# Two reordered passes in one kernel: weighings inside the linear part of the first attention, and the turn of the next tokens ahead of the transformer's second scores

## The chip, the cores and the metric

The kernel runs on one core of one Trainium2 chip. The metric is the device time of one execution in microseconds (us). A core has five engines that run their own instruction streams and meet at semaphores: TensorE (PE; its weight loads are shown apart as PEld), VectorE (DVE), ScalarE (ACT), GpSimd (POOL) and SyncE (SP), which here only issues DMAs. TensorE writes to PSUM, which has eight banks of 2 KB in each of 128 partitions; VectorE and ScalarE empty them.

## The reference

Eight sequences of 512 tokens with 128 features go through four stages, each with a layer norm ahead of it and a residual around it:

```python
x = x + attn_a(layernorm(x))   # 16 heads of 64
x = x + ffn(layernorm(x))      # 16 experts, 8 chosen, and a shared one
x = x + attn_b(layernorm(x))   # a transformer of 6 layers
x = x + ffn(layernorm(x))
```

The first attention turns the queries by a state before the softmax. Per head, with chunks of 128 tokens:

```python
SK = cumsum(kk[i] * vk[j], over tokens) + SK_state      # 64 x 64 for every token
y = q @ (SK / (sqrt(sum(SK * SK)) + 1e-8))              # the new query
scores = rotary(y) @ rotary(k).T / sqrt(64)             # causal
out = softmax(scores) @ v
```

A layer of the transformer:

```python
phi(x) = concat(exp(u - nrm), exp(-u - nrm))            # u = x @ omega, 16 features a head
scores = tril(phi(q) @ phi(k).T)                        # linear attention, 16 heads of 8
a = (scores @ v + phi(q) @ kv_before) / (sums + 1e-6)
h1 = layernorm(x + a @ Wo + bo);  x = layernorm(h1 + relu(h1 @ W1 + bf1) @ W2 + bf2)
```

## The kernel before

The first attention (`attention_block`) goes over 8 pairs of heads, and for each over the 8 sequences; one such period is a slot, 64 in all. In a slot one sequence ("in") is projected and goes through the linear part, while the softmax of the one before ("mix") and the output of the one before that ("out") are done. What an engine does in a slot is a list of steps, written out by hand in `AttentionPlan` (lines 204 to 217): SLOT is TensorE's order, ACT, DVE and POOL are those of the others. `pipeline` (line 146) walks through them and calls `body(step, slot, sequence)` for each. No loop is left at run time; the instructions stand in the program one after another.

The steps that matter here, in TensorE's order of before:

- P0, P1, P2, P3 project the tokens (line 457) from x_hi and x_lo, which GpSimd has split off the tokens of the next sequence in its step Xn (lines 400 and 403). P3 also gives k_own, which ScalarE copies (line 678). SP then swaps its rows in pairs by two DMAs (line 354), and GpSimd makes k_sin and the turned keys of it (lines 420 and 424), ahead of Xn in its queue.
- S0 to S3 are the scores of chunk 0 to 3 (lines 599 and 603). VectorE takes the largest (line 798) and the shift (801), ScalarE the exponential (704). T0 to T3 transpose the weights that come out (618) into banks t0 and t1, ScalarE copies them (692), and W0 to W3 are the weighings: the products with the values (632), all into bank z. T3 and W3 of a sequence fall into the next slot.
- St makes the chunks' states (534, 540). Yi and Yj are the two passes inside the chunks (475), each of 32 small matmuls; they add into the same banks, so Yj waits until Yi's last result is written, by the semaphore y_intra, and Ys waits for Yj's. Ys (563) adds the product with the state. From its banks VectorE makes zk (769) and its running sum by a scan (772), and ScalarE y_own (684), which a DMA swaps; of both halves VectorE makes the next query (780 to 784).
- inc (575) waits for the scan and gives the norm, whose root is GpSimd's (428) and whose reciprocal is VectorE's (790).
- In the slot in which the next pair's weights are built, VectorE makes w_hi and w_lo (717, 719) ahead of its part of Ys.

The transformer (`transformer_block`, from line 848) has 6 layers of 8 slots, with lists in `TransformerPlan` (lines 831 to 841). TensorE's steps:

- turn transposes the tokens of "in" (1146); ScalarE copies them to oT (1307). project (1156) makes q and k of it, values (1161) v. ScalarE spreads q and k (1313, 1315), mapq and mapk (1170) multiply by omega, ScalarE takes exponentials (1323, 1330).
- S0 and S1 are the scores of heads 0 to 7 and 8 to 15: 64 matmuls each, of 32 rows (1100), from qz and phi_k into banks s0 to s3. VectorE masks them into "mixed" (1484). A0 and A1 multiply by the values and by the sums of before (1120, 1124): 120 matmuls each. A1 of a sequence comes in the next slot.
- nums (1227) transposes the numerators; VectorE divides (1499 to 1504) and gives att, which the step att (1236) transposes. Wo (1245), the norm on VectorE and GpSimd, h1 (1252), F1 (1258) and F2 (1266) follow. VectorE adds F2's result (1531) before it works on nums.
- first_part (1367) and second_part (1380) normalise the transformer's input on VectorE, sequence by sequence in the first layer, with a power on GpSimd between them (1009).

FILLS says which banks a step fills, in what order; every wait for a bank is counted from it. Banks w0 and w1 are filled in a slot by turn, project, keys, sums, nums, F1 and F2.

Of the kernel before, what the change touches and what calls it, by code (L numbers as in the profile page):

```python
# [198 lines left out]
class AttentionPlan:  # L199
# [3 lines left out]

    SLOT = ("P0 T3 S0 P1 W3 inv P2 S1 L outs T0 P3 weights S2 Xn St T1 Yi Yj Ys S3 W0 T2 inc W1 W2").split()
    LEAD = "X P0 P1 P2 L P3 Xn St Yi Yj Ys inc".split()
    ACT = "P0 T3 S0 P1 P2 inv S1 T0 P3 N S2 Ys T1 T2 S3".split()
    DVE = "S0 W3 N S1 L outs S2 St P3 weights Ys S3 inc rot scale".split()
# [619 lines left out]
class TransformerPlan:  # L827

    NORMS, NORMED = [], 0

    SLOT = ("turn att project values Wo mapq A1 mapk h1 keys weights F1 sums S0 F2 nums A0 S1").split()
    LEAD = "turn project values mapq mapk keys sums S0 A0 S1".split()
    FIRST = "turn project values mapq A1 mapk keys weights sums S0 nums A0 S1".split()
    TAIL = "att Wo A1 h1 F1 F2 nums".split()
    END = "att Wo h1 F1 F2".split()
    ACT = "turn att project mapq A1 mapk h1 keys qz weights F1 A0".split()
    DVE = "values Wo Wo_norm keys weights F1 sums S0 F2 nums F2_norm S1".split()
    WITH = dict(Wo_norm="Wo", F2_norm="F2", qz="mapq")
    FILLS = dict(weights="", turn="w0", project="w1 w0", values="n1", mapq="s0 s1", mapk="s2 s3", keys="w0 w1", sums="w0",
                 S0="s0 s1 s2 s3", S1="s0 s1 s2 s3", A0="n0", A1="n1",  # L840
# [9 lines left out]
def transformer_block(nc, mem, ins, B):  # L850
# [17 lines left out]
    with ExitStack() as ctx:  # L868
# [25 lines left out]
        oT = sb("oT", [P, SEQ])  # L894
# [49 lines left out]
        with nc.Block() as block:  # L944
# [37 lines left out]
            def wait_free(e, bank, slot, step, n=0):  # L982

                e.wait_ge(emptied[bank], slot.fill(bank, step) + (n + 1))

            def chunk(c):
                return slice(c * P, (c + 1) * P)

            @block.gpsimd
            def _(pool):  # L990
# [29 lines left out]
                def body(step, slot, sequence):  # L1020
                    if step == "S1" and slot.of("in") + 3 < B:
                        power(slot.of("in") + 3)
# [53 lines left out]
            def _(pe):  # L1076
# [29 lines left out]
                def attend(slot, t, parity):  # L1106
# [6 lines left out]
                    for r in range(4):  # L1113
                        wait_free(pe, f"s{r}", slot, "A0" if t == 0 else slot.steps[0])
                    pe.nop(nofuse=True)
# [14 lines left out]
                def body(step, slot, sequence):  # L1130
                    def free(bank, n=0):
                        wait_free(pe, bank, slot, step, n)
# [4 lines left out]
                    if step == "turn":  # L1137
# [3 lines left out]
                        else:  # L1141
                            pe.wait_ge(s["o_new"], slot.of("in") + 2)
                        free("w0")
                        tokens = sequence_of(mem["o"], sequence["in"])
                        for c in range(TILES):
                            t = nc.tensor.transpose(ps["w0"][:, chunk(c)], tokens[:, chunk(c)], mem["ident"][:])
                        t.then_inc(filled["w0"], 1)
                    elif step == "project":
                        if slot.new_weights:
                            for made in made_in.values():  # L1150
                                pe.wait_ge(made, slot.layer + (2 + slot.shift))
                            pe.nop(nofuse=True)
                        ready("w0", "turn")
                        for bank, n in (("w1", 0), ("w0", 1)):
                            free(bank)
                            nc.tensor.matmul(ps[bank][:], w_in[:, n, :], oT[:], start=True,
                                             stop=True).then_inc(filled[bank], 1)
# [6 lines left out]
                    elif step in ("mapq", "mapk"):  # L1164

                        j = ("mapq", "mapk").index(step)
                        ready(("w1", "w0")[j], "project")
                        for t_, bank in enumerate((("s0", "s1"), ("s2", "s3"))[j]):
# [41 lines left out]
                    elif step == "S1":  # L1210
                        ready("s3", "mapk")
                        scores(slot, 1)
# [60 lines left out]
            def _(act):  # L1273
# [26 lines left out]
                def body(step, slot, sequence):  # L1300
# [3 lines left out]
                    if step == "turn":  # L1304

                        full("w0")
                        nc.scalar.copy(oT[:], ps["w0"][:]).then_inc(emptied["w0"], 1)
                    elif step == "project":
                        for j, bank in enumerate(("w1", "w0")):
                            full(bank)  # L1310
                            for t_ in range(2):
                                half = slice(64 * t_, 64 * t_ + 64)
                                nc.scalar.activation(proj[j][t_][0:64, :], ps[bank][half, :], ACT.Identity,
                                                     bias=cols_in[half, j:j + 1])
                                t = nc.scalar.activation(proj[j][t_][64:P, :], ps[bank][half, :], ACT.Square,
                                                         bias=cols_in[half, j:j + 1])
                            t.then_inc(emptied[bank], 1)
# [44 lines left out]
            def _(dve):  # L1362
# [70 lines left out]
                def body(step, slot, sequence):  # L1433
# [46 lines left out]
                    elif step[0] == "S":  # L1480
                        t_ = int(step[1])
                        for r in range(4):
# [4 lines left out]
                                                    ALU.mult).then_inc(emptied[f"s{r}"], 1)  # L1487
                        if t_ == 1 and slot.of("in") + 2 < B:
                            second_part(slot.of("in") + 2)
                        if t_ == 1 and slot.of("in") + 3 < B:  # L1490
                            first_part(slot.of("in") + 3)
# [671 lines left out]
```

## Time and profile before

| | |
|---|---|
| median of three executions | 3400.91 us (3398.37 to 3407.23) |
| the profiled execution | 3400.49 us, of which the profile's span is 3398.7 us |
| TensorE busy | 3102.2 us (91%), granted clock 0.978 of full speed on average |
| VectorE, ScalarE, GpSimd busy | 2502.3 (74%), 1960.1 (58%), 1294.2 us (38%) |
| DMA, instruction packets of queue q8 | 428, 7.01 MB |

The stages follow one another: the first attention runs to about 1350 us of the span, the first feed-forward to about 1700, the transformer to about 3040, and the last feed-forward to the end. Times in rows are from the span's start. A matmul's end is modelled, so the distance from one step's start to the next one's is the surer number. In a timeline, "[0.33 <-DVE a_zk_upto L772]" is the engine's idle time ahead of the row and what ended it; "issue" means that the profile shows nothing that it waited for. The instruction packets of q8 are 16 KB each.

### The profile page before, as it was taken

What the parts mean: (1) busy time and instruction counts of PE and PEld (TensorE: products, weight loads), DVE (VectorE), ACT (ScalarE), POOL (GpSimd) and SP (SyncE); (2) the same over time, 40 slices, a digit from 0 to 9 for tenths busy, and PEclk for the clock granted to TensorE, in tenths of its full rate; (3) what the DMA queues carried; (4) which work ended last, traced back from release to release, by engine and by line L of the source; (5) the groups of instructions that cost most, each with busy time, mean ns of one, the idle gap of its engine ahead of it and who ended that gap; (6) DMA issues with size and microseconds to landing.
All of it is one profiled execution on the core that took longest, in us unless ns stands there. A gap on an engine that the chain in (4) does not pass through costs nothing. (4 is left out here: it accounts for less than half of the span.)

```text
span 3398.7 us, 125252 instructions
## 1 busy us (share of the span) xinstructions
PE 3102.2 (91%) x53104; PEld 2312.0 (68%) x53104; DVE 2502.3 (74%) x6181; ACT 1960.1 (58%) x4062; POOL 1294.2 (38%) x1036
## 2 busy tenths in 40 slices
PE   7999999999999998799968999999999999967999
PEld 5777777777777776577736666666666666645777
DVE  6767776767676776777658888888888888847776
ACT  4666666666666666566544555555555555525665
POOL 4433333333333333355523333333333333334555
PEclk9999999999999999899989999999999999988999
DMA  3000000000000000233310000000000000002343
GB/s 112 27 32 29 34 30 30 29 32 27 32 27 32 27 30 24 82 110 110 100 33 3 3 18 3 4 17 3 18 3 12 9 3 3 3 1 88 116 121 101
DMA packets 75973, 129.36 MB, mean 38 GB/s; under 512 B 11424, under 2 KB 21152, under 8 KB 75040
## 3 DMA queue, kind: packets, MB, share of 16 engines
q1 hardware_dynamic: 75424, 121.36, 10.9%
q8 instruction: 428, 7.01, 0.8%
q14 instruction: 121, 0.99, 0.1%
HBM read 85.15 MB, written 2.62 MB: 26 GB/s over the span
## 5 line engine op out<-in xcount | busy, mean ns | idle before, releaser
L704 ACT ACTIVATE a_prob<-a_s,a_shift,a_scale 128x128 f32<-128x128 f32 (+3 forms) x512 | 312.3, 614 | 242.3 <-DVE a_shift L801 232.3
L1849 POOL TENSOR_TENSOR ffn_weighed<-ffn_silu,ffn_shares 128x512 f32<-128x512 f32 x256 | 333.4, 1305 | 263.4 <-ACT ffn_silu L1813 241.3
L798 DVE TENSOR_REDUCE a_neg_max<-a_s 128x2 f32<-128x256 f32 (+3 forms) x256 | 209.1, 817 | 282.5 <-PE a_s L603 282.4
L420 POOL TENSOR_TENSOR a_k_sin<-a_k_swap,sin_swap 128x512 f32<-128x512 f32 x64 | 85.3, 1332 | 752.2 <-DMA a_k_swap<-a_k_own 752.2
L1032 POOL TENSOR_TENSOR t_rstd<-t_var_eps,minus_half 128x4 f32<-128x4 f32 x96 | 97.8, 1018 | 671.2 <-DVE t_var_eps L1422 671.2
L1965 DVE TENSOR_TENSOR ffn_ps_u<-ffn_weighed,ffn_ps_u 128x512 f32<-128x512 f32 x256 | 177.5, 693 | 154.6 <-POOL ffn_weighed L1849 152.3
L1337 ACT COPY t_num<-t_n 128x512 f32<-128x512 f32 x96 | 56.3, 586 | 402.8 <-PE t_n L1124 402.3
L1484 DVE TENSOR_TENSOR t_mixed<-t_s,upto 128x512 f32<-128x512 f32 x384 | 237.8, 681 | 10.6 <-PE t_s L1100 10.6
L1813 ACT ACTIVATE ffn_silu<-ffn_ps_g 128x512 f32<-128x512 f32 x272 | 163.6, 602 | 126.9 <-PE ffn_ps_g L1703 110.8
L692 ACT COPY a_probT<-a_t 128x128 f32<-128x128 f32 (+3 forms) x512 | 194.2, 434 | 65.0 <-PE a_t L618 62.4
L1798 ACT CAST ffn_h_hi<-ffn_ps_u 128x512 fp32r<-128x512 f32 x272 | 159.4, 586 | 124.5 <-DVE ffn_ps_u L1965 119.6
L599 PE MATMUL a_s<-a_keys,a_query 64*128 64x128 f32 (+3 forms) x1024 | 205.3, 478 | 4.1 <-ACT a_prob L704 4.1
L1124 PE MATMUL t_n<-t_mixed,t_v_pad 128*32 128x64 f32 x6144 | 183.4, 221 | 8.2 <-DVE t_mixed L1484 5.1
L632 PE MATMUL a_z<-a_probT,a_tok 128*64 128x128 f32 x2560 | 187.1, 285 | 2.7 <-ACT a_probT L692 2.7
L1941 DVE TENSOR_TENSOR ffn_h_lo<-ffn_ps_u,ffn_h_hi 128x512 fp32r<-128x512 f32 x272 | 185.8, 683 | 0.5 <-ACT ffn_h_hi L1798 0.5
L1266 PE MATMUL t_w<-t_w,t_hid 128*128 128x128 f32 x1536 | 184.2, 278 | 2.1 <-DVE t_hid L1523 2.1
L1266 PEld LDWEIGHTS t_w<-t_w,t_hid 128*128 128x128 f32 x1536 | 175.1, 192 | 11.6 <-issue 11.6
L1042 POOL TENSOR_TENSOR t_scaled<-t_xn,t_rows 128x512 f32<-128x512 f32 x96 | 122.3, 1274 | 141.9 <-DVE t_xn L1429 141.9
L1124 PEld LDWEIGHTS t_n<-t_mixed,t_v_pad 128*32 128x32 f32 x6144 | 142.5, 110 | 48.2 <-issue 45.1
L1429 DVE TENSOR_SCALAR t_xn<-t_o_bias,t_mean_var,t_rstd 128x128 f32<-128x128 f32 x384 | 118.9, 371 | 55.5 <-POOL t_rstd L1032 55.5
L1453 DVE COPY t_v_pad<-t_v_tok 64x256 f32<-64x256 f32 x192 | 155.4, 810 | 5.6 <-PE t_n L1124 3.6
L1120 PE MATMUL t_n<-t_phi_q,t_kv 128*32 128x64 f32 x5376 | 159.0, 220 | 0.0
(233 smaller groups left out, 8930.7 us busy)
## 6 DMA issues: line engine op xcount, KB each, us to landing
ffn_shares<-ffn_spread SPq DMA_DIRECT2D x256, 256.0 KB, 3.2
a_k_swap<-a_k_own SPq DMA_DIRECT2D x128, 128.0 KB, 2.3
a_y_swap<-a_y_own SPq DMA_DIRECT2D x128, 128.0 KB, 2.0
staged<-in_pairs SPq DMA_DIRECT2D x8, 384.0 KB, 3.5
t_next<-in_t_w SPq DMA_DIRECT2D x12, 256.0 KB
t_next_rows<-in_t_rows SPq DMA_DIRECT2D x6, 448.0 KB
x<-in_x SPq DMA_DIRECT2D x8, 256.0 KB, 5.8
out<-x SPq DMA_DIRECT2D x8, 256.0 KB, 3.8
```

The lines of the kernel that those rows point to most:

```text
L599: nc.tensor.matmul(ps[f"s{h}"][:, 0:(c + 1) * P], query[slot.parity][rows(1 - h), own], keys[slot.parity][rows(1 - h), 0:(c + 1) * P], sta ...
L632: t = nc.tensor.matmul(ps["z"][rows(h), c * P:(c + 1) * P], values[:, j, P + h * HD:P + (h + 1) * HD], probT[c % 2][:, h, j * P:(j + 1) * ...
L692: nc.scalar.copy(probT[c % 2][:, :, 0:(c + 1) * P] .rearrange("p h (j s n) -> p h j s n", s=2, n=HD)[:, :, :, half, :], ps[f"t{half}"][:, ...
L704: nc.scalar.activation(prob[c % 2][h][:, 0:(c + 1) * P], ps[f"s{h}"][:, 0:(c + 1) * P], ACT.Exp, bias=shift[:, k:k + 1], scale=scale[slot. ...
L798: nc.vector.tensor_reduce(neg_max[:, two], ps_s[:, :, 0:(c + 1) * P], AX.X, ALU.max, negate=True).then_inc(s["negs"], 1)
L1124: mm = nc.tensor.matmul(ps[bank][strip(r), at], v_pad[:, u, 4 * t + r, :, :].rearrange("p h n -> p (h n)"), mixed[t][r // 2 * 2 + u % 2][: ...
L1266: t = nc.tensor.matmul(ps["w1"][:, chunk(c)], hid[f][:, chunk(c)], w_2[:, f, :], start=f == 0, stop=f == FT - 1)
L1484: nc.vector.tensor_tensor(mixed[t_][r][:], ps[f"s{r}"][:].rearrange("p (u h n) -> p u h n", u=TILES, h=2), mem["upto"][:].unsqueeze(1).uns ...
L1813: nc.scalar.activation(silu[n % 2][:], ps_g[n % 2][:], ACT.Silu).then_inc(silu_done, 1)
L1849: nc.gpsimd.tensor_tensor(weighed[n % 2][:], silu[n % 2][:], shares[k % RING][:], ALU.mult).then_inc(weighed_done, 1)
L1941: nc.vector.tensor_tensor(h_lo[n % 3][:], ps_u[n % 3][:], h_hi[n % 3][:].bitcast(F32), ALU.subtract).then_inc(lo_done, 1)
L1965: nc.vector.tensor_tensor(ps_u[n % 3][:], (weighed if i else silu)[n % 2][:], ps_u[n % 3][:], ALU.mult).then_inc(hid_done, 1)
```

## The change

In the first attention TensorE's steps T1, W0 and W1 change place: Yi, T1, Yj, W0, Ys, and later T2, W1, inc, W2. ScalarE copies T1's result before y_own instead of after it. In the transformer the step S1 leaves the end of a slot and comes second in the next one, behind turn, on all engines; since turn was the first step there, TensorE's order changes from "A0, S1, turn, att" to "A0, turn, S1, att". turn now fills w1, and project w0, then w1. second_part and first_part, with GpSimd's power, move from S1 to S0. No instruction is added and none is left out.

```diff
-    SLOT = ("P0 T3 S0 P1 W3 inv P2 S1 L outs T0 P3 weights S2 Xn St T1 Yi Yj Ys S3 W0 T2 inc W1 W2").split()
+    SLOT = ("P0 T3 S0 P1 W3 inv P2 S1 L outs T0 P3 weights S2 Xn St Yi T1 Yj W0 Ys S3 T2 W1 inc W2").split()
-    ACT = "P0 T3 S0 P1 P2 inv S1 T0 P3 N S2 Ys T1 T2 S3".split()
+    ACT = "P0 T3 S0 P1 P2 inv S1 T0 P3 N S2 T1 Ys T2 S3".split()
...
-    SLOT = ("turn att project values Wo mapq A1 mapk h1 keys weights F1 sums S0 F2 nums A0 S1").split()
-    LEAD = "turn project values mapq mapk keys sums S0 A0 S1".split()
+    SLOT = ("turn S1 att project values Wo mapq A1 mapk h1 keys weights F1 sums S0 F2 nums A0").split()
+    LEAD = "turn project values mapq mapk keys sums S0 A0".split()
...
-    DVE = "values Wo Wo_norm keys weights F1 sums S0 F2 nums F2_norm S1".split()
+    DVE = "S1 values Wo Wo_norm keys weights F1 sums S0 F2 nums F2_norm".split()
-    FILLS = dict(weights="", turn="w0", project="w1 w0", values="n1", mapq="s0 s1", mapk="s2 s3", keys="w0 w1", sums="w0",
+    FILLS = dict(weights="", turn="w1", project="w0 w1", values="n1", mapq="s0 s1", mapk="s2 s3", keys="w0 w1", sums="w0",
...
-                    if step == "S1" and slot.of("in") + 3 < B:
+                    if step == "S0" and slot.of("in") + 3 < B:
                         power(slot.of("in") + 3)
...
                     for r in range(4):
-                        wait_free(pe, f"s{r}", slot, "A0" if t == 0 else slot.steps[0])
+                        wait_free(pe, f"s{r}", slot, "A0" if t == 0 else "Wo" if "Wo" in slot.steps else "mapq")
...
-                        free("w0")
+                        free("w1")
...
                     elif step == "S1":
-                        ready("s3", "mapk")
                         scores(slot, 1)
...
-                        if t_ == 1 and slot.of("in") + 2 < B:
+                        if t_ == 0 and slot.of("in") + 2 < B:
                             second_part(slot.of("in") + 2)
-                        if t_ == 1 and slot.of("in") + 3 < B:
+                        if t_ == 0 and slot.of("in") + 3 < B:
                             first_part(slot.of("in") + 3)
```

TensorE's instructions in a slot of the first attention, from St to the end of the slot (L475 is Yi and Yj, L618 the transposes T1 and T2, L632 the weighings, L563 Ys, L575 inc; one row here is two matmuls in the profile where the operands are f32):

```order
 L540 MATMUL a_a<-a_tok 64x64 x8
+L475 MATMUL a_a<-a_lin,a_tok 64x64 x16
 L618 MATMUL a_t<-ident,a_prob_0 128x64 x4
 L618 MATMUL a_t<-ident,a_prob_1 128x64 x4
-L475 MATMUL a_a<-a_lin,a_tok 64x64 x32
+L475 MATMUL a_a<-a_lin,a_tok 64x64 x16
+L632 MATMUL a_z<-a_probT,a_tok 64x128 x2
 L563 MATMUL a_a<-a_qv,a_state 64x64 x32
```

Yi and Yj, which stood side by side, are parted by T1, and W0's two products stand between Yj and Ys. Further on in the same slot:

```order
-L632 MATMUL a_z<-a_probT,a_tok 64x128 x2
 L618 MATMUL a_t<-ident,a_prob_0 128x64 x6
 L618 MATMUL a_t<-ident,a_prob_1 128x64 x6
+L632 MATMUL a_z<-a_probT,a_tok 64x128 x4
 L575 MATMUL a_a<-twos_own,a_zk_upto 32x2 x16
-L632 MATMUL a_z<-a_probT,a_tok 64x128 x10
```

W1's four products now come before inc, and W2's six stay behind it. In the transformer, TensorE from the end of A0 (L1124) to project (L1156), before:

```order
L1124 MATMUL t_n<-t_mixed_1,t_v_pad 32x64 x2
L1124 MATMUL t_n<-t_mixed_3,t_v_pad 32x64 x2
L1100 MATMUL t_s<-t_qz,t_phi_k 64x128 x32
L1146 MATMUL t_w<-ident,o 128x128 x4
L1236 MATMUL t_n<-ident,t_att 128x128 x4
L1156 MATMUL t_w<-t_oT,t_w_in 128x512 x2
```

and now, with most line numbers smaller by one:

```order
L1124 MATMUL t_n<-t_mixed_1,t_v_pad 32x64 x2
L1124 MATMUL t_n<-t_mixed_3,t_v_pad 32x64 x2
L1146 MATMUL t_w<-ident,o 128x128 x4
L1100 MATMUL t_s<-t_qz,t_phi_k 64x128 x32
L1235 MATMUL t_n<-ident,t_att 128x128 x4
L1156 MATMUL t_w<-t_oT,t_w_in 128x512 x2
```

S1 (L1100) and turn (L1146) have changed places. On VectorE, in the first layer, from the last mask of S0 to the sum behind F2, now:

```order
L1483 TENSOR_TENSOR t_mixed_3<-t_s,upto 128x512
L1385 TENSOR_SCALAR o<-x,t_first_mean_var,t_first_rstd 128x128 x4
L1369 BN_STATS t_first_stats<-x 128x6 x4
L1374 BN_AGGR t_first_mean_var<-t_first_stats 128x2 x4
L1376 TENSOR_SCALAR t_first_var_eps<-t_first_mean_var 128x4
L1530 TENSOR_TENSOR t_o_bias<-t_w,t_h1b 128x512
```

Before, the four rows in the middle stood behind S1's masks, ahead of the row of values (v_tok).

## Rows read from the trace of the kernel before

**Rows 1.** Windows of the first attention and of layers 1 to 5: start:end, length, busy.
```profile
20.00:1345.00 1325.00, 1251.26 (x23679) 955.70 (x23680) 932.16 (x2108) 831.45 (x2163) 475.20 (x332) 0.99 0.09 33
...
1913.36:2970.18 1056.82, 992.69 (x21763) 706.96 (x21761) 871.38 (x2339) 594.28 (x990) 370.24 (x334) 1.00 0.03 8
```

**Rows 2.** What TensorE waits for from 40 to 1340 us: total, times, longest.
```profile
PE a_a L575 <- DVE a_zk_upto L772: 39.1, 61, 3.0
```

**Rows 3.** Timeline of TensorE, a quiet period: start, length, and idle time ahead.
```profile
960.96 0.46 PE L618 MATMUL a_t<-ident,a_prob 64*128 64x64 f32 x8
961.35 0.69 PE L475 MATMUL a_a<-a_lin,a_tok 64*64 64x64 f32 x32
962.22 0.69 PE L475 MATMUL a_a<-a_lin,a_tok 64*64 64x64 f32 x32 [0.18 <-PE a_a L475]
963.04 1.16 PE L563 MATMUL a_a<-a_qv,a_state 64*64 64x64 f32 x64
...
965.27 0.44 PE L632 MATMUL a_z<-a_probT,a_tok 128*64 128x128 f32 x4
965.64 0.59 PE L618 MATMUL a_t<-ident,a_prob 64*128 64x64 f32 x12
966.56 0.43 PE L575 MATMUL a_a<-twos_own,a_zk_upto 128*32 128x2 f32 x32 [0.33 <-DVE a_zk_upto L772]
966.93 1.31 PE L632 MATMUL a_z<-a_probT,a_tok 128*64 128x128 f32 x20
968.17 0.50 PE L457 MATMUL a_a<-a_x_hi,a_w_hi 128*128 128x512 f32 x1
```

**Rows 4.** Timeline of GpSimd and of VectorE in the same period.
```profile
964.83 0.61 POOL L400 CAST a_x_hi<-xT 128x512 fp32r<-128x512 f32 x1
965.58 2.01 POOL L403 TENSOR_TENSOR a_x_lo<-xT,a_x_hi 128x512 fp32r<-128x512 f32 x1
...
965.08 1.43 DVE L772 TENSOR_TENSOR_SCAN a_zk_upto<-ones,a_zk 128x512 f32<-128x512 f32 x1
```

**Rows 5.** A late period: GpSimd, TensorE, and DMA queue q8 from 712.4 to 716.2.
```profile
720.67 1.27 POOL L403 TENSOR_TENSOR a_x_lo<-xT,a_x_hi 128x512 fp32r<-128x512 f32 x1
...
722.00 0.50 PE L457 MATMUL a_a<-a_x_hi,a_w_hi 128*128 128x512 f32 x1
...
q8 instruction: 1, 0.02, 1.6%
```

**Rows 6.** Timeline of TensorE in a slot in which the next weights are built.
```profile
511.16 0.61 PE L575 MATMUL a_a<-twos_own,a_zk_upto 128*32 128x2 f32 x32 [2.71 <-DVE a_zk_upto L772]
```

**Rows 7.** Transformer, a hole in S1: TensorE, and q8 from 1963.2 to 1965.8.
```profile
1965.74 0.43 PE L1100 MATMUL t_s<-t_qz,t_phi_k 32*64 32x128 f32 x2 [1.05 <-issue]
...
1967.43 1.98 PE L1156 MATMUL t_w<-t_oT,t_w_in 128*128 128x512 f32 x4 [0.24 <-ACT t_oT L1307]
...
q8 instruction: 1, 0.02, 2.4%
```

**Rows 8.** Transformer, a clean period: TensorE's S1, turn and att, then VectorE.
```profile
2306.71 1.21 PE L1100 MATMUL t_s<-t_qz,t_phi_k 32*64 32x128 f32 x64
2307.85 0.66 PE L1146 MATMUL t_w<-ident,o 128*128 128x128 f32 x4
2308.73 0.63 PE L1236 MATMUL t_n<-ident,t_att 128*128 128x128 f32 x4 [0.23 <-issue]
...
2304.46 0.69 DVE L1531 TENSOR_TENSOR t_o_bias<-t_w,t_h1b 128x512 f32<-128x512 f32 x1 [0.43 <-PE t_w L1266]
...
2308.21 0.42 DVE L1504 TENSOR_TENSOR t_att<-t_n,t_inv 128x256 f32<-128x256 f32 x1
```

**Rows 9.** First layer: VectorE's second_part and values, and TensorE's h1.
```profile
1798.48 1.39 DVE L1386 TENSOR_SCALAR o<-x,t_first_mean_var,t_first_rstd 128x128 f32<-128x128 f32 x4
...
1801.28 0.69 DVE L1441 TENSOR_TENSOR t_v_tok<-t_n,t_bv 128x512 f32<-128x512 f32 x1
...
1808.66 1.11 PE L1252 MATMUL t_n<-ident,t_xn 128*128 128x128 f32 x4 [2.75 <-DVE t_xn L1429]
```

More of the change, by code:

```diff
@@ L829 @@
     NORMS, NORMED = [], 0
-    SLOT = ("turn att project values Wo mapq A1 mapk h1 keys weights F1 sums S0 F2 nums A0 S1").split()
-    LEAD = "turn project values mapq mapk keys sums S0 A0 S1".split()
-    FIRST = "turn project values mapq A1 mapk keys weights sums S0 nums A0 S1".split()
-    TAIL = "att Wo A1 h1 F1 F2 nums".split()
+    SLOT = ("turn S1 att project values Wo mapq A1 mapk h1 keys weights F1 sums S0 F2 nums A0").split()
+    LEAD = "turn project values mapq mapk keys sums S0 A0".split()
+    FIRST = "turn S1 project values mapq A1 mapk keys weights sums S0 nums A0".split()
+    TAIL = "S1 att Wo A1 h1 F1 F2 nums".split()
     END = "att Wo h1 F1 F2".split()
     ACT = "turn att project mapq A1 mapk h1 keys qz weights F1 A0".split()
-    DVE = "values Wo Wo_norm keys weights F1 sums S0 F2 nums F2_norm S1".split()
+    DVE = "S1 values Wo Wo_norm keys weights F1 sums S0 F2 nums F2_norm".split()
     WITH = dict(Wo_norm="Wo", F2_norm="F2", qz="mapq")
-    FILLS = dict(weights="", turn="w0", project="w1 w0", values="n1", mapq="s0 s1", mapk="s2 s3", keys="w0 w1", sums="w0",
+    FILLS = dict(weights="", turn="w1", project="w0 w1", values="n1", mapq="s0 s1", mapk="s2 s3", keys="w0 w1", sums="w0",
                  S0="s0 s1 s2 s3", S1="s0 s1 s2 s3", A0="n0", A1="n1",
@@ L1142, in body @@
                             pe.wait_ge(s["o_new"], slot.of("in") + 2)
-                        free("w0")
+                        free("w1")
                         tokens = sequence_of(mem["o"], sequence["in"])
                         for c in range(TILES):
-                            t = nc.tensor.transpose(ps["w0"][:, chunk(c)], tokens[:, chunk(c)], mem["ident"][:])
-                        t.then_inc(filled["w0"], 1)
+                            t = nc.tensor.transpose(ps["w1"][:, chunk(c)], tokens[:, chunk(c)], mem["ident"][:])
+                        t.then_inc(filled["w1"], 1)
                     elif step == "project":
@@ L1152, in body @@
                             pe.nop(nofuse=True)
-                        ready("w0", "turn")
-                        for bank, n in (("w1", 0), ("w0", 1)):
+                        ready("w1", "turn")
+                        for bank, n in (("w0", 0), ("w1", 1)):
                             free(bank)
@@ L1166, in body @@
                         j = ("mapq", "mapk").index(step)
-                        ready(("w1", "w0")[j], "project")
+                        ready(("w0", "w1")[j], "project")
                         for t_, bank in enumerate((("s0", "s1"), ("s2", "s3"))[j]):
@@ L1304, in body @@
                     if step == "turn":
-                        full("w0")
-                        nc.scalar.copy(oT[:], ps["w0"][:]).then_inc(emptied["w0"], 1)
+                        full("w1")
+                        nc.scalar.copy(oT[:], ps["w1"][:]).then_inc(emptied["w1"], 1)
                     elif step == "project":
-                        for j, bank in enumerate(("w1", "w0")):
+                        for j, bank in enumerate(("w0", "w1")):
                             full(bank)
```

## The prediction

> **What bounds the kernel now.** I read the windows by stage first. In the first attention TensorE is busy 1251.3 of 1325 us, in layers 1 to 5 of the transformer 992.7 of 1056.8, and the next engine, VectorE, 932.2 and 871.4 [rows 1]: TensorE's instruction stream is the bound, and only its idle time can be won. So next I read what TensorE waits for in the first attention: 39.1 us at inc, for VectorE's scan, and far behind it 0.18 a period between the two linear passes Yi and Yj, for its own results [rows 2, 3].
>
> One quiet period shows both [rows 3]. Yi starts at 961.35, Yj 0.87 us later, after an idle of 0.18; Yj's neighbour Ys follows 0.82 us later, though such a pass ends 0.69 after its start: it waits for the mark y_intra again. Without the waits one pass would issue in about 0.62, so the two cost 0.25 + 0.20. Then S3, W0, T2, and 0.33 of idle before inc at 966.56. P0 of the next period starts at 968.17, 20.10 us after this one's. I count times below from P0.
>
> But a second chain runs beside it. After P3, k_own goes through the swap DMA to GpSimd: k_sin, keys, x_hi, x_lo, and the next P0 needs x_lo. In the quiet period x_lo (2.01 us long) ends 0.58 before P0; it lies under the scan, which starts at 965.08 and lasts 1.43 [rows 4]. In a late period x_lo ends at 721.94 and P0 starts at 722.00: **here GpSimd sets the period** (20.38) and TensorE's own work has 0.15 to spare. A 16 KB instruction packet on q8 lies in the 4 us in which the swap runs there [rows 5]; in the quiet period there is none. Of the 62 periods from the second P0 on, I counted 28 short ones (20.1 to 20.3, the swap not late), 23 late ones (20.4 to 21.1), 7 in which w_hi and w_lo are built (TensorE idles up to 2.98 before inc; [rows 6] show 2.71) and 4 that follow such a one.
>
> In the transformer the timeline shows the largest idle inside S1: two matmuls before its end it stops for 1.05 us, and one packet of q8 lies in the 2.6 us before that [rows 7]. In 19 of the 40 periods of layers 1 to 5 S1 has such a hole (0.44 to 1.33), always 2.15 to 2.8 us after a q8 packet starts. Those 19 last 27.04 on average, the clean ones 25.6. In a clean period S1 starts at 2306.71 and turn 1.14 later; att waits 0.23, for VectorE's quotient, which ends at 2308.63; project comes 0.47 after att [rows 8]. So a clean period is bound by VectorE at att. After a hole it is project that waits, 0.24, for the copy of oT [rows 7].
>
> **The change, part by part.**
>
> *Stage a: T1 between Yi and Yj, W0 between Yj and Ys, W1 ahead of inc.* Nothing is added. T1 costs 0.39 (960.96 to 961.35) and W0 0.37 (965.27 to 965.64) wherever they stand [rows 3], both more than the waits that they cover, so 0.45 of waits go. T1 stood ahead of Ys before; W0 is new there. So Ys starts 0.37 - 0.45 = 0.08 earlier, and zk and the scan do too, and the wait before inc ends 0.08 earlier. Behind inc only W2 is left, 6 of the 10 products that take 1.24 [rows 3], so P0 comes 0.37 + 0.75 after inc starts. A short period: 18.41 + 1.12 = 19.53 instead of 20.10. ScalarE's chain behind the scan (exp, qv, T3's copies) then arrives with nothing to spare, so I take 0.46 of the 0.57: 28 x 0.46 = **12.9**. A late period: x_hi, then x_lo queue behind the scan on GpSimd, so they come 0.08 earlier and that is all: 23 x 0.08 = **1.8**. In the 7 with weights, the scan's end is set by VectorE's queue (w_lo), W1 comes off the path behind inc: 7 x 0.5 = **3.5**. ScalarE's T1 copies move into the 1.57 us in which it waits for Ys; they cost nothing there. If that cover failed, y_own's copy would be 0.65 late, and query, the next S0, with it.
>
> How GpSimd fares is the place for a rule. The row: x_lo takes 2.01 under the scan, 1.27 without it [rows 4, 5]. The Trainium skill, "SBUF — State Buffer", section "Who interferes with whom", says that VectorE and GpSimd share a port pair, and that who comes first holds it for a whole instruction. The trace agrees for x_lo. By that rule (3367 instead of 3354) the cast x_hi (964.83, 0.61 long), which ends after the scan's new start, could lose its place and be late in the short periods too; that is rival A.
>
> *Stage b: turn ahead of S1.* A0 and S1 are many small matmuls; turn is 4 large ones, which take 0.6 (2307.85 to S1's new start). The packet is asked for during A0 in nearly all 19, so turn lies between asking and needing, and the hole shrinks by up to 0.57. oT is now copied while S1 runs, so the 0.24 at project goes, and the 0.23 that VectorE leaves at att takes up more. A hole of 1.05, counted from the turn before: att at 26.74 instead of 27.61 (clean: 26.49), project 1.2 earlier; one of 0.7: back to clean, 1.05 gained. 19 x 1.1 = **20.9**. Clean periods gain nothing: att still waits for VectorE. No row shows A0, turn, S1 in this order: the bounds are 0 (the hole stays whole) and 27.2 (all 19 x 1.43 goes). I take 1.1, as worked out from the one hole.
>
> The rule that speaks against it: the Trainium skill, "Runtime: NRT & Kernel Launch", section "Instruction fetch mechanics", says that fetching is hidden since "NX dispatches slower than IRAM_CTRL fills". The rows above show holes of over 1 us behind a packet; the trace does not agree (with the rule 3375, by the rows 3354). If the holes had another cause, turn would not fill them: rival B.
>
> *First layer: first_part and second_part behind S0's masks, ahead of F2.* They take 2.80 on VectorE (1798.48 to 1801.28) [rows 9]. Now they hold values and GpSimd's o_bias, and h1 idles 2.75, behind which the four transposes take 1.11 where four like them (turn) take 0.66 [rows 8, 9]: the clock is at the lower of its two levels, 1.2 GHz. Moved, they hold F2's sum, and through it att, by 2.80 less VectorE's present 0.43 of waiting there [rows 8], 2.4. turn waits for w1, which F2's sum frees, so this idle splits in two, 0.9 and 1.5, each too short for what was seen to cost the clock. Three periods of 28.0, one of 26.6 and one of 26.5 against 28.1, 32.8, 27.6, 30.1 and 28.5 now, less 2.7 of first-load waits that stay: 7. I take **5**, since the clock may still fall once. Bounds: all 8.4 of h1 idle and two falls won back, less nothing, +12; and four falls at 3.5, -14.
>
> *A layer's start.* VectorE's and ScalarE's copies of w_1, w_2 and w_o no longer stand behind S1, so Wo's wait (0.3 to 0.9) goes: 5 x 0.5 = **2.5**.
>
> GpSimd's power moves with first_part, before F2's own power; it is idle there. SP issues the same DMAs in the same order.
>
> Sum: 12.9 + 1.8 + 3.5 + 20.9 + 5 + 2.5 = 46.6. The profiled execution took 3400.49, the median is 3400.91: **3354 us**.
>
> **Rivals.**
> A. *GpSimd holds stage a.* x_hi loses the port to the scan, in short periods as in late ones: x_hi and x_lo end behind it, P0 at 20.3. Then 12.9 goes: 3367. For: the margin between the cast's start and the scan's falls from 0.25 to 0.17. Against: the cast still starts first.
> B. *The holes in S1 are not shortened*, for fetching keeps step with instructions, not time: 20.9 goes: 3375. For: the packet is sometimes asked for right at S1's start (3 of 19). Against: the hole ends at a nearly constant time after the packet.
> C. *Slower: the parts ahead of F2 cost the clock.* In layer 0 att idles 2.4 in one piece, four or five times, and each costs up to 3.5 of half-rate matmuls (the 32.8 period had that), while h1's waits stay because o_bias is late anyway: 5 x 5.9 = +29.5. Alone this gives 3354 + 5 + 29.5 = 3388, no change. It decides from the point where the holes of B stay too: 3409, slower. For: idle of 2.71 cost the clock. Against: the split, and o_bias, which nothing holds now.
>
> **How the numbers follow.** Forecast 0.62 (3340 to 3364, by misjudging short periods by 0.2 x 28 and holes by 0.3 x 19); A 0.13; B 0.13; C alone 0.05, C with B 0.03; something unseen that eats all 0.04. Likeliest: 3354. Range 3338 to 3380: it takes in A and B and leaves out C and the unseen. A measurement here tells 0.3% from no change, 10.2 us, so faster is below 3390.7: 0.62 + 0.13 + 0.13 and half of C alone give 0.90; I keep 0.89. Same 0.06, slower 0.05.
>
> **What would show it.** Yj's and Ys's waits gone; short periods of 19.5 to 19.7; late ones still 20.3, x_lo ending 0.06 before P0; inc's wait still near 0.3. S1's holes under 0.8, the periods with a hole near 25.9, clean ones still 25.6 with att's 0.2. In layer 0 no idle at h1, and about 2.4 split between turn and att. Wrong would be: short periods above 20 (A), holes unchanged (B), half-rate clock near 1800 to 1870 (C).

## The result, and the profile after

Before and after were timed in turn: 3407.23 us (3398.37 to 3411.44) and 3375.16 us (3371.33 to 3381.27), five executions each. The ratio is 0.9921, with a 95% interval of 0.9905 to 0.9937: 0.8% faster, where 1.4% was forecast (3354 against 3400.49). The profiled execution after took 3371.33 us, 29.2 less than the one before.

| part, by TensorE's timeline | before | after | change | forecast |
|---|---|---|---|---|
| first attention, first P0 to the last slot's | 1305.5 | 1297.0 | -8.5 | -18.2 |
| transformer, first seven periods, turn to turn | 204.3 | 189.7 | -14.6 | -5 |
| transformer, layers 1 to 5, turn to turn | 1056.8 | 1048.2 | -8.6 | -23.4 |

The rest of the program, unchanged, is 2.5 us longer. The windows that answer to [rows 1] are these (start:end, length, busy time of PE, PEld, DVE, ACT, POOL, then PE's clock, DMA share, GB/s):

```profile
20.00:1336.50 1316.50, 1243.76 (x23666) 950.11 (x23667) 941.97 (x2104) 826.45 (x2160) 477.12 (x333) 0.98 0.09 33
1892.88:2941.09 1048.21, 993.90 (x21767) 706.98 (x21761) 866.96 (x2342) 594.84 (x990) 370.93 (x334) 1.00 0.03 8
```

TensorE's idle time in the first attention stayed at 73 us. What it waits for there from 40 to 1331.5 us (total, times, longest) shows why:

```profile
PE a_a L575 <- DVE a_zk_upto L772: 41.1, 57, 2.9
PE a_a L457 <- POOL a_x_lo L403: 17.5, 31, 0.6
```

The first row is [rows 2] again. The second is new; the view of before has no wait of P0 for x_lo. The next two fences show where it comes from. First a short period, TensorE and then GpSimd with VectorE:

```profile
590.64 0.44 PE L632 MATMUL a_z<-a_probT,a_tok 128*64 128x128 f32 x4
591.00 1.16 PE L563 MATMUL a_a<-a_qv,a_state 64*64 64x64 f32 x64
...
594.78 0.43 PE L575 MATMUL a_a<-twos_own,a_zk_upto 128*32 128x2 f32 x32 [0.48 <-DVE a_zk_upto L772]
595.15 0.88 PE L632 MATMUL a_z<-a_probT,a_tok 128*64 128x128 f32 x12
595.95 0.50 PE L457 MATMUL a_a<-a_x_hi,a_w_hi 128*128 128x512 f32 x1
...
593.03 0.61 POOL L400 CAST a_x_hi<-xT 128x512 fp32r<-128x512 f32 x1
593.79 2.00 POOL L403 TENSOR_TENSOR a_x_lo<-xT,a_x_hi 128x512 fp32r<-128x512 f32 x1
...
593.06 1.67 DVE L772 TENSOR_TENSOR_SCAN a_zk_upto<-ones,a_zk 128x512 f32<-128x512 f32 x1
```

y_intra's waits are gone, and W2 alone stands behind inc, as forecast. The period is 19.69 long (up to 19.80 in others) where [rows 3] had 20.10. But x_lo ends at 595.79, only 0.16 before P0 (it was 0.58), and the cast starts 0.03 before the scan (it was 0.25, [rows 4]; 0.17 was forecast). The scan now takes 1.67 where it took 1.43.

Then a late period. k_own's copy ended at 297.21, and queue q8 from 297.2 to 300.2 shows (packets, MB, share):

```profile
q8 instruction: 1, 0.02, 2.8%
```

The timeline of GpSimd, VectorE and TensorE behind it:

```profile
301.24 1.28 POOL L420 TENSOR_TENSOR a_k_sin<-a_k_swap,sin_swap 128x512 f32<-128x512 f32 x1 [12.74 <-DMA a_k_swap<-a_k_own]
303.91 1.54 POOL L400 CAST a_x_hi<-xT 128x512 fp32r<-128x512 f32 x1
305.59 1.27 POOL L403 TENSOR_TENSOR a_x_lo<-xT,a_x_hi 128x512 fp32r<-128x512 f32 x1
...
303.38 1.66 DVE L772 TENSOR_TENSOR_SCAN a_zk_upto<-ones,a_zk 128x512 f32<-128x512 f32 x1
...
306.91 0.50 PE L457 MATMUL a_a<-a_x_hi,a_w_hi 128*128 128x512 f32 x1 [0.58 <-POOL a_x_lo L403]
```

TensorE reaches P0 early, as its new order allows, and waits 0.58 for x_lo: what it won is handed back at the period's end, as in [rows 5]. Leaving out the slots that build weights and those behind them, 48 periods are left: 23 with the cast at 0.61 (19.86 on average; before 30 at 20.25) and 25 with the cast at 1.54 (20.48; before 18 at 20.41).

A slot in which weights are built answers to [rows 6]:

```profile
509.75 1.26 POOL L403 TENSOR_TENSOR a_x_lo<-xT,a_x_hi 128x512 fp32r<-128x512 f32 x1
...
509.77 2.32 DVE L772 TENSOR_TENSOR_SCAN a_zk_upto<-ones,a_zk 128x512 f32<-128x512 f32 x1
...
512.15 0.60 PE L575 MATMUL a_a<-twos_own,a_zk_upto 128*32 128x2 f32 x32 [2.83 <-DVE a_zk_upto L772]
```

and the window behind it has TensorE's clock at 0.50:

```profile
512.20:517.00 4.80, 4.80 (x50) 3.43 (x50) 3.52 (x8) 2.22 (x5) 1.96 (x1) 0.50 0.02 3
```

In the transformer, TensorE in a clean slot, then S1's second part in a slot with a hole:

```profile
2154.76 0.66 PE L1146 MATMUL t_w<-ident,o 128*128 128x128 f32 x4
2155.35 1.21 PE L1100 MATMUL t_s<-t_qz,t_phi_k 32*64 32x128 f32 x64
2156.79 0.63 PE L1235 MATMUL t_n<-ident,t_att 128*128 128x128 f32 x4 [0.23 <-issue]
...
2182.50 0.89 PE L1100 MATMUL t_s<-t_qz,t_phi_k 32*64 32x128 f32 x37 [0.66 <-issue]
```

Against [rows 7, 8]: in the 41 slots from layer 1 on there are 14 holes of 0.35 or more in S1 or turn instead of 21 (8.2 us instead of 19.3), the longest 0.81 instead of 1.33; each of them, before and after, ends 2.15 to 2.8 us behind the start of a q8 packet. Project's wait for oT is gone, and att's 0.23 stays. But h1 waits 10.5 us in layers 1 to 5 where it waited 3.9. One such place is a layer's first slot: GpSimd, then VectorE's sum behind Wo, then h1:

```profile
2186.95 0.82 POOL L1000 COPY t_rows<-t_next_rows 128x768 f32<-128x768 f32 x1
2187.74 0.45 POOL L1001 TENSOR_TENSOR t_be_bf<-t_next_rows 128x128 f32<-128x128 f32 x1
2188.33 1.28 POOL L1028 TENSOR_TENSOR t_o_bias<-o,t_rows 128x512 f32<-128x512 f32 x1
...
2189.70 0.69 DVE L1511 TENSOR_TENSOR t_o_bias<-t_n,t_o_bias 128x512 f32<-128x512 f32 x1 [2.25 <-POOL t_o_bias L1028]
...
2194.91 0.65 PE L1251 MATMUL t_n<-ident,t_xn 128*128 128x128 f32 x4 [1.50 <-DVE t_xn L1428]
```

VectorE's sum waits 2.25 for o_bias. The kernel before shows how little h1 had to spare there. These are VectorE's last step ahead of h1 and h1 itself, first in that slot, then in an ordinary slot with a hole in S1:

```profile
2212.51 1.38 DVE L1429 TENSOR_SCALAR t_xn<-t_o_bias,t_mean_var,t_rstd 128x128 f32<-128x128 f32 x4 [1.13 <-POOL t_rstd L1032]
2213.94 0.66 PE L1252 MATMUL t_n<-ident,t_xn 128*128 128x128 f32 x4 [0.17 <-DVE t_xn L1429]
...
2054.68 1.38 DVE L1429 TENSOR_SCALAR t_xn<-t_o_bias,t_mean_var,t_rstd 128x128 f32<-128x128 f32 x4 [1.13 <-POOL t_rstd L1032]
2056.89 0.60 PE L1252 MATMUL t_n<-ident,t_xn 128*128 128x128 f32 x4
```

h1 starts 0.06 behind VectorE's end in all five first slots and in the last layer's slot with a hole, and 0.83 behind it here (0.48 to 0.83 in the 14 slots like it).

The other place is every slot of the last layer, in which GpSimd also adds the result to x ahead of o_bias:

```profile
2866.13 1.26 POOL L1052 TENSOR_TENSOR x<-x,o 128x512 f32<-128x512 f32 x1
2867.35 1.26 POOL L1028 TENSOR_TENSOR t_o_bias<-o,t_rows 128x512 f32<-128x512 f32 x1
...
2873.56 0.66 PE L1251 MATMUL t_n<-ident,t_xn 128*128 128x128 f32 x4 [1.28 <-DVE t_xn L1428]
```

A hole in S1 falls before turn in one kernel and behind it in the other, so slots are compared from the end of A0. The five first slots of a layer took 136.9 us and now 139.3, the last layer's five 134.4 and 134.6, and the other 31 took 813.4 and now 801.2. The whole gain of layers 1 to 5 lies in ordinary slots.

The first layer, TensorE, against [rows 9]:

```profile
1783.65 0.63 PE L1146 MATMUL t_w<-ident,o 128*128 128x128 f32 x4 [0.52 <-DVE t_o_bias L1530]
1787.08 0.63 PE L1235 MATMUL t_n<-ident,t_att 128*128 128x128 f32 x4 [1.67 <-issue]
1797.48 0.60 PE L1251 MATMUL t_n<-ident,t_xn 128*128 128x128 f32 x4
```

The idle splits in two, h1 waits no more, and its transposes take 0.60 instead of 1.11.

### The profile page after: what moved, and what is told of

Its sections match the earlier page's. It is cut to its first block and busy times, and to the rows that moved or that the text cites. A ratio compares the mean times of both kernels' runs of the same rounds, so it can differ in the third digit from the quotient of the medians.

```text
span 3369.6 us, 125204 instructions
## 1 busy us (share of the span) xinstructions
PE 3095.5 (92%) x53104; PEld 2309.6 (69%) x53104; DVE 2507.1 (74%) x6181; ACT 1956.5 (58%) x4062; POOL 1295.9 (38%) x1036
## 5 line engine op out<-in xcount | busy, mean ns | idle before, releaser
L632 PE MATMUL a_z<-a_probT,a_tok 128*64 128x128 f32 x2560 | 200.0, 286 | 3.4 <-ACT a_probT L692 3.3
L1124 PE MATMUL t_n<-t_mixed,t_v_pad 128*32 128x64 f32 x6144 | 186.6, 223 | 5.3 <-DVE t_mixed L1483 4.9
L1124 PEld LDWEIGHTS t_n<-t_mixed,t_v_pad 128*32 128x32 f32 x6144 | 143.8, 111 | 45.4 <-issue 42.0
```

The costliest lines, as they stand in the source:

```text
L632: t = nc.tensor.matmul(ps["z"][rows(h), c * P:(c + 1) * P], values[:, j, P + h * HD:P + (h + 1) * HD], probT[c % 2][:, h, j * P:(j + 1) * ...
L1124: mm = nc.tensor.matmul(ps[bank][strip(r), at], v_pad[:, u, 4 * t + r, :, :].rearrange("p h n -> p (h n)"), mixed[t][r // 2 * 2 + u % 2][: ...
```

## Experiments

Theory: in each stage a second chain through GpSimd stands just behind TensorE's own work, and takes over where TensorE is relieved. The main rival is that the terms of the sum were each a bit too large. All but e11 were timed in five rounds. Ratios are to the kernel before, timed beside them; times within stages are from the profiled executions.

**e1 and e2: each half of the change alone.** The two lists of AttentionPlan as changed and all else as before, and the reverse.

> Only the first attention's order is changed (T1, W0 and W1 moved, ScalarE's T1 copies with them); the transformer is as before. Theory, from the two profiles: the first attention gains 8.5 us, because its late periods gain nothing and more periods are late: 3396 where before has 3404.5, ratio 0.9975. Rival, the sum of the prediction for this stage: 18.2 us, 3386, ratio 0.9946. In both the short periods are 19.7 to 19.8; in the theory at least 28 of the periods have a cast to x_hi of 1.54 us (before: 22), in the rival 23 or fewer.

Measured: 3399.3 us, ratio 0.9986 (0.9976 to 0.9996). P0 waits for x_lo 33 times, 19.0 us in all, and 33 periods have the late cast. This is the theory's side, and still less gained than it said; the rival's 0.9946 is out.

> Only the transformer is changed; the first attention is as before. Theory: 21 us gained (some 13 in layer 0, some 8 in layers 1 to 5), ratio 0.9938; the first slot of each layer takes 27.4 to 27.8 us counted from the end of A0, as before (27.3 to 27.6), with h1 waiting 1.3 to 2.0 in it. Rival, the prediction's sum for the transformer: 28.4 us, ratio 0.9917, with the first slots at 26.0 or less.

Measured: 3382.07 us, 0.9936 (0.9921 to 0.9951), as in the theory. First slots take 27.5 on average (27.4 before). The ratios multiply to 0.9922: the halves add, and neither spoils the other.

**e3: first_part and second_part back at S1.**

```diff
-                        if t_ == 0 and slot.of("in") + 2 < B:
-                            second_part(slot.of("in") + 2)
+                        if t_ == 1 and slot.of("in") + 1 < B:
+                            second_part(slot.of("in") + 1)
```

(first_part and the power likewise.)

> The changed kernel with first_part, second_part and GpSimd's power put back behind S1's masks, ahead of the values. Theory: h1's idle of 2.75 in layer 0 and the half-rate matmuls behind it come back, and layer 0 gives back 10 to 14 us: ratio to before 0.9921 + 0.0035 = 0.9956. Rival, the size of the prediction: 5 us, ratio 0.9936. A second rival: most of layer 0's gain comes from the holes in S1, and the parts' place is worth 0 to 2: ratio 0.9925.

Measured: 3386.23 us, 0.9949 (0.9936 to 0.9962), and 9.7 us more in layer 0. h1 in layer 0 is as it was, at the lower clock again:

```profile
1829.96 1.11 PE L1251 MATMUL t_n<-ident,t_xn 128*128 128x128 f32 x4 [2.75 <-DVE t_xn L1428]
```

So the place of the parts is worth 9.7 us, twice the term of the prediction and just under the 10 to 14 of the theory, and the order of turn and S1 the rest of layer 0's gain, 4.9.

**e4: x_hi and x_lo ahead of k_sin on GpSimd.** They depend only on P3's end, and GpSimd waits 2.7 us or more for the swap there.

```diff
-    POOL = "X N P3 weights Xn inc".split()
+    POOL = "X N Xn P3 weights inc".split()
```

> The changed kernel with one move on GpSimd in the first attention: x_hi and x_lo of the next tokens (step Xn) come ahead of k_sin and keys, into the time in which GpSimd waits for the swapped keys. Theory: the 30 periods in which x_lo ends last (20.3 to 20.8 us) fall to TensorE's own 19.6 to 19.8, about 0.75 each; 22 us less than the changed kernel, ratio to before 0.986, and no idle ahead of P0. Rival: those periods are late for something on TensorE or ScalarE too, so that P0 only waits elsewhere: under 5 us less, ratio over 0.9905. Second rival: x_hi and x_lo collide with VectorE where they now stand and make k_sin and keys late: no gain or a loss.

Measured: 3329.42 us, 0.9777 (0.9762 to 0.9791): 49 us less than the changed kernel by the ratios, 46 by the medians, which were timed apart, and 48.5 in the first attention of the profiles. That is the theory, at twice its size. An ordinary period (GpSimd, VectorE, TensorE; P0 stood at 590.12):

```profile
601.24 0.61 POOL L400 CAST a_x_hi<-xT 128x512 fp32r<-128x512 f32 x1 [8.90 <-PE a_a L457]
602.00 1.27 POOL L403 TENSOR_TENSOR a_x_lo<-xT,a_x_hi 128x512 fp32r<-128x512 f32 x1
603.80 1.27 POOL L420 TENSOR_TENSOR a_k_sin<-a_k_swap,sin_swap 128x512 f32<-128x512 f32 x1 [0.54 <-DMA a_k_swap<-a_k_own]
...
606.98 1.22 DVE L772 TENSOR_TENSOR_SCAN a_zk_upto<-ones,a_zk 128x512 f32<-128x512 f32 x1
...
608.26 0.73 PE L575 MATMUL a_a<-twos_own,a_zk_upto 128*32 128x2 f32 x32
```

A quiet period now takes 19.35, an ordinary one 19.61 on average (20.19 in the changed kernel). The half of the gain that the theory had not seen is the scan. Alone it takes 1.22; with the cast 0.03 ahead of it, 1.67; with x_lo 0.02 ahead of it, 2.32. The Trainium skill's rule ("SBUF — State Buffer", section "Who interferes with whom", who comes first holds the port pair for its instruction) is borne out both ways, nearly to the full length: waiting for all of the cast (0.61) or of x_lo (1.27) would make the scan 1.80 or 2.47. The other way round the late cast, 0.5 behind the scan, took 1.54 instead of 0.61. In a weight slot of e4:

```profile
489.23 1.22 DVE L772 TENSOR_TENSOR_SCAN a_zk_upto<-ones,a_zk 128x512 f32<-128x512 f32 x1
...
490.51 0.43 PE L575 MATMUL a_a<-twos_own,a_zk_upto 128*32 128x2 f32 x32 [1.92 <-DVE a_zk_upto L772]
```

```profile
490.60:496.00 5.40, 5.40 (x86) 4.31 (x88) 4.19 (x11) 4.17 (x11) 1.96 (x1) 1.00 0.02 3
```

inc idles 1.92 instead of 2.83, and the granted clock from there on (the window's row) is 1.00 (2.4 GHz), where it was 0.50 (1.2 GHz). In two of the seven weight slots the clock still fell. The seven weight slots and the seven behind them took 306.2 us in the changed kernel and 287.6 here.

**e5: the same move in the kernel before.**

> The kernel before, with Xn ahead of k_sin and keys on GpSimd and nothing else. Theory: GpSimd held 25 late periods of before (20.37 and more) and slows the scan in the weight periods; TensorE's own work takes 20.10, so the late ones fall to 20.1: 25 x 0.3, and some 10 us in the 7 weight periods and those behind them: 17 us less than before, ratio 0.995. The reorder of the first attention is then worth 48.5 + 8.5 - 17 = 40 us on top of Xn ahead, where it is worth 5 to 8 without. Rival: Xn ahead is worth its 46 us by itself, whatever the order of TensorE: ratio 0.986, the short periods below 20.

Measured: 3376.15 us, 0.9908 (0.9892 to 0.9925). The first attention takes 1305.5 before, 1275.2 with Xn ahead, 1297.0 with the new order, 1248.5 with both. In these four profiles the new order is worth 8.5 alone and 26.7 behind Xn ahead; over all runs the first attention takes 1304.1 and 1305.5 with neither, 1289.3 to 1297.2 with the new order, and 1241.4 to 1250.8 with both. Both sizes of the theory missed (17 and 40), and the rival's 46 missed by about as much: Xn ahead is worth 30 here. The theory had not counted the scan. The rival's other sign did not come: the quiet period is 20.02, TensorE's own, and not below 20.

**e9 and e10: parts of the new order, with Xn ahead.** e9 puts W1 back behind inc, e10 T1 ahead of Yi, W0 behind S3, and ScalarE's T1 behind Ys.

> The changed kernel with Xn ahead (the run of 0.9777), and W1 put back behind inc; T1 and W0 stay where the change put them. Theory: with GpSimd out of the way every period shows TensorE's order at its full price: inc waits some 0.45 for the scan again and the four products of W1 stand behind it, a short period takes 19.8 instead of 19.35, 25 us more than the run of 0.9777, ratio to before 0.985. Rival: W1's place is worth little and the two inner moves made the gain: under 8 us more, ratio under 0.980.

> The changed kernel with Xn ahead, and T1 and W0 put back (T1 ahead of Yi, W0 behind S3, ScalarE's T1 copies behind y_own); W1 stays ahead of inc. Theory: Yj's and Ys's waits for y_intra come back, Ys and the scan start 0.2 later, and inc waits as much: a short period at 19.6, 14 us more than the run of 0.9777, ratio 0.982. Rival: the scan has slack by now, inc does not wait, and only the 0.35 of waits remain, or ScalarE's chain eats them: between 0 and 4 us more, or over 20.

Measured: e9 3342.05 us, 0.9827 (0.9812 to 0.9842), quiet period 19.67; e10 3347.46 us, 0.9843 (0.9828 to 0.9858), 20.01. inc in e9, and in e10:

```profile
397.98 0.43 PE L575 MATMUL a_a<-twos_own,a_zk_upto 128*32 128x2 f32 x32 [0.62 <-DVE a_zk_upto L772]
```

```profile
397.99 0.43 PE L575 MATMUL a_a<-twos_own,a_zk_upto 128*32 128x2 f32 x32
```

Without any of it the period is 20.02, with all of it 19.35. T1 and W0 alone give 0.35 (y_intra's waits are gone and Ys comes 0.23 earlier), W1 alone nothing (inc waits for no scan there, so it only changes sides), and W1 on top of them 0.32. By the ratios e9 gives back 17 us, where 25 were expected, and e10 22, where 14 were. The 0.57 that the prediction counted for a short period is 0.67 once GpSimd is out of the way, and it takes all three moves.

**e6 and e7: o_bias earlier.** e6, in a layer's first slot, copies one of six rows, makes o_bias, then copies the rest. e7, in the last layer, adds to x behind the next o_bias.

```diff
-                    nc.gpsimd.tensor_copy(rows[:].rearrange("p a n -> p (a n)"), next_rows[:, P:7 * P])
+                    nc.gpsimd.tensor_copy(rows[:, 0, :], next_rows[:, P:2 * P]).then_inc(row_made, 1)
...
                         nc.gpsimd.tensor_tensor(o_bias[:], tokens, row(0), ALU.add).then_inc(s["o_bias"], 1)
+                        if later:
+                            other_rows(later.pop())
```

> The changed kernel; in a layer's first slot GpSimd copies only the row that o_bias needs, makes o_bias, and copies the other five rows and makes be1_bf2 behind it. Theory: o_bias holds h1 there; it comes 1.05 us earlier, and the five first slots of layers 1 to 5 fall from 27.4 to 27.8 (29.1 in layer 1) to 26.4 to 26.8: 5 to 7 us less than the changed kernel, ratio to before 0.9904. Rival: VectorE's copies of w_1 and w_2, which now stand ahead of S1's masks, hold the values and Wo's sum, and h1 still waits 1.0 or more: no change, ratio 0.992.

> The changed kernel; in the last layer GpSimd adds a sequence's result to x behind the next slot's o_bias instead of ahead of it. Theory: this sum of 1.28 us on GpSimd holds o_bias and with it h1 in the last layer's slots (idle 0.5 to 1.3 at h1, 4.5 in all): 4.5 us less than the changed kernel, those slots at 25.5 to 26.3 instead of 26.8 to 27.1, ratio to before 0.9908. Rival: h1 waits there for something else: no change.

Measured: e6 3370.31 us, 0.9895 (0.9874 to 0.9916); e7 3369.94 us, 0.9890 (0.9870 to 0.9911). The first slots fell from 139.3 to 133.2, the last layer's five from 134.6 to 129.7, each as the theory said. The slots show it and the whole times do not: both ratios overlap the changed kernel's interval, and part of the difference is the untouched first attention (1289.3 and 1290.4 instead of 1297.0). h1 in e6, then in e7:

```profile
2184.82 0.66 PE L1262 MATMUL t_n<-ident,t_xn 128*128 128x128 f32 x4 [0.55 <-DVE t_xn L1439]
```

```profile
2871.57 0.66 PE L1261 MATMUL t_n<-ident,t_xn 128*128 128x128 f32 x4
```

**e8: all three moves on GpSimd, and e12: VectorE's copies later too.** At a layer's start, e12 moves the copies of cols_v, w_1 and w_2 behind the statistics of Wo, where VectorE waits for the root; TensorE waits for them at F1.

> The changed kernel with all three moves on GpSimd: Xn ahead of k_sin, o_bias ahead of the other rows, the last layer's sum behind o_bias. Theory: they touch different places and add: 3329.4 - 5.5 - 4.5 = 3319, ratio to before 0.9748. Rival: in the transformer the two smaller moves only uncover the next wait (VectorE's quotient at att): 3325 or more, ratio over 0.9765.

> The kernel with all three moves on GpSimd; at a layer's start VectorE's copies of cols_v, w_1 and w_2 move from ahead of S1's masks to behind the statistics of Wo, where VectorE idles 1.13 for the root, and TensorE waits for them at F1 instead of Wo. Theory: they slow GpSimd's scaled by 0.45 and hold the masks by 0.85 at present; the five first slots fall from 26.5 to 26.8 to 26.1 or less: 2 to 3 us less, ratio 0.972. Rival: GpSimd's chain of scaled, o, row and o_bias alone holds h1, and without the collision only 0.45 each is won at most, or the copies delay the norm: no difference that the five rounds show.

Measured: e8 3315.86 us, 0.9727 (0.9707 to 0.9747), a little below the theory's 0.9748, with the rival's 0.9765 out; e12 3301.13 us, 0.9705 (0.9692 to 0.9719), the lowest median, though the two intervals overlap. The first slots of e12 take 130.6, those of e8 134.8. One of e8's five has a hole of another kind, in A0, behind a q8 packet:

```profile
2369.78 0.30 PE L1145 MATMUL t_n<-t_mixed,t_v_pad 128*32 128x64 f32 x3 [1.61 <-issue]
```

Without it 2.6 us are left, within the theory's 2 to 3. The first attention of e12, whose program is e8's, took 9.4 us less in the profile, with 13 late swaps instead of 31, which is chance of the kind shown below. So 2.6 us in the first slots is what e12's move is shown to give.

**e11: turn's transposes done twice.** Eight transposes instead of four, on top of e8, in three rounds.

```diff
-                        for c in range(TILES):
+                        for c in list(range(TILES)) * 2:
```

> The kernel with all three moves on GpSimd (the run of 0.9727); turn does its four transposes twice, into the same bank, 0.6 us more of large matmuls between A0 and S1. Theory (fetching keeps time): the holes in S1, now 0.4 to 1.1 in some 18 slots, shrink by 0.6 once more and are under 0.5; a slot with a hole costs 0 to 0.15 more, a clean one 0.35 to 0.6 more (att's wait of 0.23 takes a part): 12 to 20 us more in all, ratio 0.977 to 0.979. Rival (fetching keeps step with instructions): the holes keep their length and every slot costs 0.6: 28 us more, ratio 0.981.

Measured: 3309.78 us, 0.9726 (0.9709 to 0.9743): no difference from e8, with 0.44 us of added work in every slot. The times of the theory (0.977 to 0.979) and of the rival (0.981) both missed; the holes tell them apart. Idle at S1 (L1121) in layers 1 to 5, e8 first, then e11:

```profile
PE t_s L1121 <- issue: 18.1, 57, 0.9
```

```profile
PE t_s L1121 <- issue: 9.7, 43, 0.7
```

Of 15 holes of 0.35 us or more three are left. The rival had them keep their length, so what the sequencer is short of arrives with time and not with each instruction: time spent in large matmuls ahead of S1 is time in which it arrives. The holes stay tied to packets, 2.2 to 2.8 us behind one; that the packet holds the instructions that are missing is inferred, as no run moved a packet. The rule of the Trainium skill that the prediction set against them ("Runtime: NRT & Kernel Launch", section "Instruction fetch mechanics", that fetching is hidden) does not hold in this burst. The cost of a clean slot, put at 0.35 to 0.6, was about 0.16 (25.50 became 25.66), the rest going into att's wait.

## Why the prediction was right or wrong

The measured time, 3375, is inside the forecast's range, and it is also the time of rival B. Neither says much: B did not happen, and without the 9.6 us that the first layer gave beyond its term the time would have been 3385, outside the range. Term by term:

**The short period (0.46 each).** Near in its price, 0.30 to 0.41 (20.10 became 19.69 to 19.80), and right in half of its mechanism. Ys came 0.23 earlier, not 0.08, which alone narrowed the cast's margin to 0.03. But that did not reach inc: with the cast just ahead of it the scan took 1.67 instead of 1.43, and inc started 0.03 later than before. What the short period gained here lies behind inc (1.17 instead of 1.61 to P0), where W1 had stood. That the sum took 0.46 of 0.57, for ScalarE's chain, came near by luck.

**"28 short ones" times 0.46.** This step failed. It took the number of short and late periods as the kernel's own. Whether a period is late goes with where an instruction packet falls: in before, all 28 periods in which k_sin starts over 3.2 us after k_own's copy have a q8 packet within the first microsecond behind that copy, and of the 35 others one has (swap and start 3.71 us against 2.77). The new order does not move the packets out of the way, and it leaves so little behind x_lo that any lateness shows. The 48 ordinary periods gave 5.9 us, where 14.7 was forecast for short and late ones. The number is partly chance: five kernels with the new order and GpSimd's old one have 8 to 31 such periods of 63, and a first attention of 1289.3 to 1297.2 us. That the packet delays the swap is read from this coincidence in time; no run moved a packet.

**Weight slots (3.5).** Right in size: 3.9 us. That x_lo lengthened the scan to 2.32 in six of the seven, and that this wait halved the clock behind it in most, was to be read in before and was not.

**Rival A** was the right place, GpSimd behind x_lo, at 0.13. By its own mechanism, a cast that loses its place where k_sin is on time, it struck only one of the 48 periods here (4, 6, 6 and 8 in e1, e3, e6 and e7; on time means within 14.1 of P0).

**Holes in S1 (20.9).** The mechanism was right, against rival B: they shrink by the time of turn, and e11 shrinks them again. The 14 ordinary slots that had a hole fell from 26.89 to 26.00, 12 us in all. The step that failed is "19 x 1.1": a hole in an ordinary slot gave 0.89 and not 1.1, and the five in layers' first slots, and the one in the last layer, gave nothing, since they stood ahead of another chain. **A layer's start (2.5)** failed for the same reason: Wo's wait (0.3 to 0.9) did go, but o_bias was not ready behind it. In the kernel before h1 already started there 0.06 us after VectorE's last step ahead of it, with 0.8 in ordinary slots with a hole; I had looked for what waits at project and Wo, and not for that distance. Five first slots at 1.6 each were forecast and none of it came; in layer 1 the idle of 1.73 cost the clock besides (0.74 over the 6.5 us behind it; the slot took 29.1).

**The first layer (5).** Right in sign and in the two pieces of idle (0.9 and 1.5 forecast, 0.5 and 1.7 seen), and too small: 14.6 by periods, of which e3 gives 9.7 to the parts. The term had left 2.7 for first-load waits that stay and about 2 for one more fall of the clock. One of its five periods fell to 25.9, where none under 26.5 was forecast, the two periods ahead of them gave 2.5 that no run isolates, and the idle pieces of 0.5 and 1.7 cost no clock. Rival C did not occur.

## What to carry to other kernels

- Before summing gains over periods, measure for each chain that ends in the next period how early it is (here x_lo 0.58, and VectorE's step ahead of h1 0.06 in a layer's first slot). That slack caps the gain, and is often the cheaper thing to move: one word in GpSimd's list was worth 49 us by the ratios, the whole change 27.
- A helper engine that waits for a DMA has room for work that does not depend on it; look there first for what it does at the end of the period.
- Where a count of good and bad periods goes into a sum, ask what decides it; if it is the phase of instruction packets, take it as a range.

## What the runs showed of the hardware

- An SBUF-to-SBUF swap of two DMAs of 128 KB takes 0.9 us longer when a 16 KB instruction packet starts in the microsecond after its source is ready (3.71 us against 2.77 in the kernel before).
- The scan (128x512) takes 1.22 us alone, 1.67 with the cast just ahead of it and 2.32 with x_lo just ahead of it; the cast takes 0.61, or 1.54 behind the scan.
- Four more 128x128 transposes a slot in front of a burst of 64 small matmuls cost nothing that shows in the whole time (e11 0.9726, e8 0.9727): holes of the burst and att's wait took them up.
